# Bias as a contraction row, centre tiles split evenly, eight more one-hot groups kept in DRAM

### What does this kernel compute?

```python
keys = [_morton_key(q), _morton_key(qt), _hilbert_key(q), _hilbert_key(qt)]
inds_list = [argsort(k) for k in keys]              # four orders of the 512 points
...
for inds in inds_list:                              # windows of K = 10 neighbours in each order
    neigh = gather(feats, inds)
    gf = concatenate([broadcast_to(center, (B, N, k, C)), neigh - center], axis=-1)
...
scores = einsum('bihd,bjhd->bhij', qh, qh) / sqrt(32)   # 10 x 10 for each point and head
out = einsum('bhij,bjhd->bihd', softmax(scores), qh)
fused = out @ W_lin.T + b_lin
...
h = einsum('oc,bnkc->bonk', W_conv, fused)
h = lrelu(instance_norm(h, (2, 3))).max(axis=-1)
```

### What was edited?

The bias is no longer added by a matmul of a row of ones in `centre`. The values have one more partition, which holds the bias, and the transposed weights one more partition, which holds ones; so the product of a step adds it. `centre` treats one half of its tiles in each of its two steps, where before the first step did the bias and the first matmul of all tiles, and the second step the second matmul of all tiles. Groups 8 to 15 of the first half's one-hots are stored to DRAM in steps 1 to 8 of the first pass and read back in steps 12 to 19 of the second, in place of being made again by VectorE in steps 14 to 21 of the second pass; the sorting order of the stages ends there at step 13. On TensorE, the transposes stay late for one step longer after a sorting stretch.

```diff
+CONTRACT = COLS + SPAN + 1
+KEPT = 24
...
-        "c_points": np.tile(np.pad(ind, ((0, SPAN - G), (0, 0))), (1, BH)).astype(np.float32),
+        "c_points": np.tile(np.concatenate([ind, np.zeros((SPAN - G, ROWS)), np.ones((1, ROWS))]), (1, BH)).astype(np.float32),
...
-        atT = sb("atT", [COLS + SPAN, 2, BH * ROWS], F32)
+        atT = sb("atT", [CONTRACT, 2, BH * ROWS], F32)
-        val = sb("val", [COLS + SPAN, SLOTS, BH * 64], F32)
+        val = sb("val", [CONTRACT, SLOTS, BH * 64], F32)
...
-                if close and t < STEPS and sorting(p, t):
+                if close and t < STEPS:
                     close(p, t, (p + t) % 2)
         def sorting(p, t):
-            return p < 2 and 6 <= t < 6 + NT * BH
+            return p == 0 and 6 <= t < 6 + NT * BH or p == 1 and 6 <= t < 14
+        def late_turn(p, t):
+            return t < STEPS and (sorting(p, t) or sorting(p, t - 1))
...
+        MADE = 3 * NT * BH - 8
...
-            def perm_in(j):
-                n = 3 * NT * BH + j
+            def perm_in(i):
+                n = MADE + i
                 sp.wait_ge(S["sorted_psum"], n - 7)
-                sp.wait_ge(S[f"perm_out{n % 8}"], 32)
+                sp.wait_ge(S[f"perm_out{n % 8}"], 48)
...
+                if p == HALVES and t < SLOTS:
+                    bias_in(1, s % SLOTS)
+            def bias_in(l, slot):
+                sp.dma_start(val[CONTRACT - 1:CONTRACT, slot, 0:BH * OUTS[l]].rearrange("p (a c) -> p a c", c=128),
+                             window(bias[l][:, :], 0, [[0, BH * OUTS[l] // 128], [1, 128]])).then_inc(S[f"bias_in{slot}"], 16)
...
                         if p == 0 and t == 9 + j:
-                            perm_out(j)
+                            perm_out(8 + j)
                         if p == 2 and t == (j if j < 8 else j + 4):
-                            perm_in(j)
+                            perm_in(8 + j)
+                    if p == 0 and 1 <= t < 9:
+                        perm_out(t - 1)
+                    if p == 1 and 12 <= t < 20:
+                        perm_in(t - 12)
...
                 def sort(b, nt):
-                    if q < 3:
+                    if n < MADE:
                         pe.wait_ge(S["onehot"], n + 1)
...
                 def centre(g, part):
-                    if part == 0:
-                        nc.tensor.matmul(bank[7][:, :], ones[:, :], window(bias[l][:, :], 0, [[0, 4], [1, 128]]),
-                                         start=True, stop=False, skip_group_check=True)
-                    for i in range(tiles):
+                    for i in range(tiles // 2 * part, tiles // 2 * (part + 1)):
                         n = slice(128 * (tiles * g + i), 128 * (tiles * g + i) + 128)
-                        f, weights = ((cen32[:, n], wcen[l]), (F[:, n], wdif[l]))[part]
-                        ins = nc.tensor.matmul(bank[7][:, w * i:w * i + w], f, weights[:, :], start=False, stop=part == 1,
-                                               skip_group_check=True)
+                        nc.tensor.matmul(bank[7][:, w * i:w * i + w], cen32[:, n], wcen[l][:, :], start=True, stop=False)
+                        ins = nc.tensor.matmul(bank[7][:, w * i:w * i + w], F[:, n], wdif[l][:, :], start=False, stop=True)
...
             def step(p, t, k):            # TensorE
-                if t >= STEPS or not sorting(p, t):
+                if not late_turn(p, t):
                     behind(turn, p, t - 3, 1 - k)
             def close(p, t, k):
-                behind(turn, p, t - 3, 1 - k)
+                if late_turn(p, t):
+                    behind(turn, p, t - 3, 1 - k)
...
             def close(p, t, k):           # VectorE
-                behind(exp_factor, p, t - 2, k)
+                if sorting(p, t):
+                    behind(exp_factor, p, t - 2, k)
...
-                    for j in range(NT * BH):
+                    for j in range(NT * BH if p == 0 else 8):
                         plan.setdefault(6 + j, []).append(lambda j=j: one_hots(p + 1, j))
```

More of the change, by code:

```diff
@@ L116, in build @@
         split_dram = nc.dram_tensor("split_scratch", (2, 2, B * N), F32, kind="Internal").ap()
-        perm_dram = nc.dram_tensor("perm_scratch", (NT * BH, 128, M * N), F16, kind="Internal").ap()
+        perm_dram = nc.dram_tensor("perm_scratch", (KEPT, 128, M * N), F16, kind="Internal").ap()
         value_dram = [nc.dram_tensor(f"value_scratch{q}", (HEADS + 1, SW, BH * OUTS[PASSES[q][1]]), F32, kind="Internal").ap()
@@ L139, in build @@
         bias = [sb(f"bias{l}", [1, 128], F32) for l in range(2)]
-        ones = sb("ones", [1, 128], F32)
         eps_col = sb("eps_col", [128, 1], F32)
@@ L272, in build @@
             "x_main edge_done x_ready sc_ready mx_done shifted e_ready sum_done r_ready a_ready aT_psum aT_sb "
-            "y_psum ymax_done z_pad z_out0 z_out1 "
+            "y_psum ymax_done z_pad bias_in0 bias_in1 bias_in2 bias_in3 z_out0 z_out1 "
             "var_ready std_ready "
@@ L507, in perm_out @@
             def perm_out(j):
-                n = NT * BH + j
+                n = 8 + j
                 sp.wait_ge(S["onehot"], n + 1)
@@ L512, in perm_out @@
                     .then_inc(S[f"perm_out{n % 8}"], 16)
-            def perm_in(j):
-                n = 3 * NT * BH + j
+            def perm_in(i):
+                n = MADE + i
                 sp.wait_ge(S["sorted_psum"], n - 7)
-                sp.wait_ge(S[f"perm_out{n % 8}"], 32)
-                sp.dma_start(perm[:, n % 8, :, :].rearrange("p m r -> p (m r)"), perm_dram[j])\
+                sp.wait_ge(S[f"perm_out{n % 8}"], 48)
+                sp.dma_start(perm[:, n % 8, :, :].rearrange("p m r -> p (m r)"), perm_dram[i])\
                     .then_inc(S[f"perm_in{n % 8}"], 16)
@@ L541, in window_in @@
                 freed(sp, s, "y_psum", SLOTS)
-                sp.dma_start(val[:, s % SLOTS, 0:w], value_dram[p][:, G * t:G * t + SPAN, :])\
+                sp.dma_start(val[0:CONTRACT - 1, s % SLOTS, 0:w], value_dram[p][:, G * t:G * t + SPAN, :])\
                     .then_inc(S[f"value_in{s % SLOTS}"], 16)
+                if p == HALVES and t < SLOTS:
[3 more added lines that the diff above has]
+                             window(bias[l][:, :], 0, [[0, BH * OUTS[l] // 128], [1, 128]])).then_inc(S[f"bias_in{slot}"], 16)
             def ffn_weights(k):
@@ L561, in attention_weights @@
                 sp.dma_start(causal, d["c_causal"]).then_inc(S["bind_in"], 16)
+            sp.wait_ge(S["fold_taken"], 4)
+            for slot in range(SLOTS):
+                bias_in(0, slot)
             for i in range(M * BH):
@@ L612, in _ @@
             for k in range(2):
-                pool.dma_start(atT[COLS:COLS + SPAN, k, :], d["c_points"]).then_inc(S["masks"], 16)
+                pool.dma_start(atT[COLS:CONTRACT, k, :], d["c_points"]).then_inc(S["masks"], 16)
             for q in range(len(PASSES)):
@@ L930, in sort @@
                     n = NT * (BH * q + b) + nt
-                    if q < 3:
+                    if n < MADE:
                         pe.wait_ge(S["onehot"], n + 1)
                     else:
-                        pe.wait_ge(S[f"perm_in{n % 8}"], 16 * ((n - 3 * NT * BH) // 8 + 1))
+                        pe.wait_ge(S[f"perm_in{n % 8}"], 16 * ((n - MADE) // 8 + 1))
                     if b >= 2 and nt == 0:
@@ L1187, in products @@
                 pe.wait_ge(S[f"value_in{s % SLOTS}"], 16 * (s // SLOTS + 1))
+                if p % HALVES == 0 and t < SLOTS:
+                    pe.wait_ge(S[f"bias_in{s % SLOTS}"], 16 * (l + 1))
                 freed(pe, s, "ymax_done")
@@ L1239, in _ @@
             v.memset(zero_col[:, :], 0.0)
-            v.memset(ones[:, :], 1.0)
             link(v.memset(eps_col[:, :], EPS))
@@ L1425, in one_hots @@
                     dve.wait_ge(S["sorted_psum"], n - 7)
-                if NT * BH + 8 <= n < 2 * NT * BH + 8:
-                    dve.wait_ge(S[f"perm_out{n % 8}"], 16 * ((n - NT * BH) // 8))
+                if 16 <= n < 40:
+                    dve.wait_ge(S[f"perm_out{n % 8}"], 16 * ((n - 8) // 8))
                 for m in range(M):
```

### What did one profiled run look like?

The page is one execution under the profiler, slowest core; times in us unless marked ns, Lnnn a source line. Parts: engine busy times, 40 slices in busy tenths (PEclk is TensorE's granted clock), DMA queues, the critical chain, the costliest instruction groups (busy, mean ns, idle before and its releaser), DMA issues.

```text
span 635.0 us, 15652 instructions
## 1 busy us (share of the span) xinstructions
PE 500.4 (79%) x5307; PEld 319.5 (50%) x5312; DVE 484.8 (76%) x1566; ACT 346.9 (55%) x741; POOL 380.9 (60%) x460
## 2 busy tenths in 40 slices
PE   1777773659878977898798689999777877987967
PEld 1632330236434745464466456667655555655645
DVE  7887599947997756979875696788579688878852
ACT  7459894843574644534455464546445364565242
POOL 9530595055556867646577675777576978876100
PEclk9999996977997988889899999999998787998979
DMA  3200431230754342122016375853634521111000
GB/s 82 35 18 22 156 102 26 49 93 27 257 220 156 104 89 46 33 61 65 18 44 155 79 241 159 241 165 102 152 82 144 173 68 34 50 42 43 15 0 34
DMA packets 51470, 58.42 MB, mean 92 GB/s; under 512 B 8406, under 2 KB 41084, under 8 KB 51368
## 3 DMA queue, kind: packets, MB, share of 16 engines
q1 hardware_dynamic: 39892, 49.45, 27.6%
q10 hardware_dynamic: 10464, 7.77, 3.9%
q0 software_dynamic: 1040, 0.24, 0.3%
HBM read 32.64 MB, written 17.19 MB: 78 GB/s over the span
## 4 chain that ended last, share of the span: by engine, by line
POOL 35%; issue 20%; PE 19%; DVE 16%; SPq 4%; DMA 3%; ACT 2%; POOLq 0%; DVEq 0%; ACTq 0%
POOL xq L665 18%; POOL at L683 14%; DVE arena L1409 4%; PE bank L1179 3%; PE bank L1191 3%; DVE arena L1430 3%; PE bank L1159 2%; PE bank L1005 2%; SPq L411 2%; PE bank L1151 1%; DMA arena<-split_scratch 1%; PE bank L1014 1%; PE bank L1021 1%; ACT atT L890 1%; PE bank L1167 1%
## 5 line engine op out<-in xcount | busy, mean ns | idle before, releaser
L683 POOL TENSOR_TENSOR at<-ex,rs 120x336 f32<-120x336 f32 x172 | 130.5, 758 | 141.0 <-DVE rs L1552 140.0
L665 POOL TENSOR_TENSOR xq<-arena 128x480 f16<-128x480 f32 x172 | 177.8, 1034 | 26.3 <-ACT arena L753 20.4
L882 ACT ACTIVATE ex<-bank 120x336 f32<-120x336 f32 x172 | 77.4, 450 | 184.3 <-PE bank L1167 121.7
L1541 DVE TENSOR_REDUCE mx<-bank 120x16 bf16<-120x336 f32 x172 | 85.3, 496 | 99.5 <-PE bank L1159 98.9
L1179 PE MATMUL bank<-ident,at 120*84 120x120 f32 x688 | 108.9, 284 | 29.4 <-POOL at L683 28.9
L890 ACT COPY atT<-bank 84x480 f32<-84x480 f32 x172 | 95.3, 554 | 34.8 <-PE bank L1179 34.1
L1191 PE MATMUL bank<-atT,val 105*32 105x120 f32 (+1 forms) x1376 | 95.2, 292 | 20.0 <-ACT atT L890 13.1
L1179 PEld LDWEIGHTS bank<-ident,at 120*84 120x84 f32 x688 | 73.1, 127 | 60.2 <-POOL at L683 53.0
L1159 PE MATMUL bank<-arena,xq 128*128 128x84 f16 x1376 | 89.8, 212 | 11.9 <-DMA arena<-arena 5.6
L1159 PEld LDWEIGHTS bank<-arena,xq 128*128 128x128 f16 x1376 | 77.3, 103 | 28.2 <-POOL xq L665 12.4
L1545 DVE TENSOR_REDUCE sm<-ex 120x16 f32<-120x336 f32 x172 | 84.7, 492 | 0.0
(11 more groups left out here) (207 smaller groups left out, 639.0 us busy)
## 6 DMA issues: line engine op xcount, KB each, us to landing
val<-value_scratch SPq DMA_DIRECT2D x86, 105.0 KB
perm_scratch<-arena SPq DMA_DIRECT2D x16, 512.0 KB, 3.4
arena<-perm_scratch SPq DMA_DIRECT2D x16, 512.0 KB, 7.6
val<-value_scratch SPq DMA_DIRECT2D x86, 52.5 KB
arena<-split_scratch SPq DMA_DIRECT2D x8, 512.0 KB, 5.4
arena<-arena SPq DMA_DIRECT2D x48, 66.0 KB
value_scratch<-stage ACTq DMA_DIRECT2D x10, 256.0 KB, 4.9
arena<-FX SPq DMA_DIRECT2D x32, 64.0 KB, 2.0
```

The lines of the kernel that those rows point to most:

```text
L665: ins = g.tensor_tensor(out, src, cen, ALU.subtract)
L683: g.tensor_tensor(by_head(at[0:ROWS, k, :]), by_head(ex[0:ROWS, k, :]), spread(heads(rs[0:ROWS, k, :]), SPAN), ALU.mult).then_inc(S["a_rea ...
L882: nc.scalar.activation(ex[0:ROWS, k, :], bank[k][0:ROWS, 0:BH * COLS], ACT.Exp, scale=HEAD_SCALE)\
L1541: v.tensor_reduce(heads(mx[0:ROWS, k, :]), score_columns(k), AX.X, ALU.max).then_inc(S["mx_done"], 1)
```

### What were the times without the change?

| | before |
|---|---|
| time, median of 3 runs | 637.05 us (636.95 to 637.36) |
| profiled execution, its time | 636.79 us |
| profiled execution, its span | 635.0 us |
| TensorE busy | 500.4 us (79%) |
| VectorE busy | 484.8 us (76%) |
| GpSimd busy | 380.9 us (60%) |
| ScalarE busy | 346.9 us (55%) |
| one-hots (`tensor_scalar`, VectorE) | 192 instructions, 65.0 us busy |
| mean granted clock of TensorE | 0.933 |

### What happened to the run time?

New time over old: 0.9732, so faster.

| | before | after |
|---|---|---|
| time, median of 4 runs each | 637.2 us (636.95 to 640.62) | 617.94 us (613.65 to 621.78) |
| ratio after / before | | 0.9732, 95% interval 0.9685 to 0.9778 |
| profiled execution: time, span | 636.79, 635.0 us | 621.78, 620.0 us |
| mean granted clock of TensorE | 0.933 | 0.923 |

The kernel is faster: by 17 us by the ratio (0.0268 x 637.2), by 19 us by the two medians. The profiled execution of after is the slowest of its four, so the two traces differ by only 15 us. These are the windows of after that answer to the earlier trace rows and to the other stretches in which the two kernels differ: steps 8 and 9 of the first pass (centre), steps 8 to 13 of the second (centre), steps 14 to 21 of the second (the one-hots taken out), steps 9 to 12 of the third (centre). Columns as in the earlier trace rows.

A forecast was written before the change was run, and what follows sets the result against it. Each step was taken to end late on another engine, VectorE bounding the second pass's later sorting steps, so costs went stage by stage: 4 + 3.2 + 2 = 9 us gained, so 628 us, range 622.5 to 634.

The forecast's parts named there:

- The one-hots: Second pass, eight steps rid of four one-hots each (1.70 us a step): gain at most 5.4 us, booked as 4.
- the floor of a step: Second pass's sorting steps without one-hots: TensorE, which keeps its sort, bounds a step at 2.27 us, against 2.92 before.
- clock that a denser TensorE might lose: Steps without one-hots: 4 us booked of at most 5.4; the next window ran at granted clock 0.81.
- The bias: Bias matmuls: 3.2 us for two on the second pass's chain of waits, about 2 us for three others in the loop.
- The extra contraction row: Step products, where the added row brings in the bias: costs no TensorE columns.
- The even split: Centre tiles: takes the peak from the first step; no size of its own.
- The late transposes: One transpose put late per sorting stage: small either way, no size booked.
- way to the other side: Eight added stores crowd first-pass value windows, TensorE clock about 0.8 through the rest of the second pass: about 639 us; slower 0.06.

The follow-up runs named there:

- the first four experiments: Late transposes, bias row with even split, or kept one-hots alone on the kernel before; bias matmul put back on the kernel after: 633.47, 627.73, 627.22, 625.29 us.

### Why was the prediction wrong?

The direction was right, the size was not: 628 us with a range of 622.5 to 634 was forecast, and 617.94 us was measured. Nearly all of the gain comes from two causes of about equal size. Removing the bias matmul (with the even split of the centre tiles) alone gave 627.73 us against 635.0, that is 7 to 8 us; keeping the eight groups of one-hots alone gave 627.22 us, 7 to 8 us; the late transposes alone 633.47 us, 1.5 to 1.9 us and not clear of zero. Together that is 17 us, as the whole by its ratio; by the medians the whole gave 19.

**The one-hots: the mechanism was right, the term was booked at 4 us and measured 7.57 us in its eight steps** (23.55 to 15.98 us), and about 7 us on the total when made alone. Two things were mis-sized. First, the floor of a step, that is the time which TensorE needs for it when VectorE no longer bounds it. The prediction divided TensorE's busy time by the steps of a stretch in which TensorE had waits between its groups (19.44 us over 8.6 steps, 2.27 us) and took that for what a step needs. But a group's record holds its full length, while the next group, when nothing holds it up, starts before that record ends. A step in the trace before in which TensorE was never held up shows it (start us, us, engine, line):

```profile
284.01 0.61 PE L940 MATMUL bank<-arena,fT 128*32 128x512 f16 x8
284.55 0.61 PE L1179 MATMUL bank<-ident,at 120*84 120x120 f32 x4
285.00 0.32 PE L1151 MATMUL bank<-inner_mask,rows_ind 128*128 128x336 bf16 x1
285.15 0.51 PE L1159 MATMUL bank<-arena,xq 128*128 128x84 f16 x8
285.50 0.31 PE L1167 MATMUL bank<-mx,neg_ident 120*128 120x336 bf16 x1
285.81 0.41 PE L1191 MATMUL bank<-atT,val 105*32 105x120 f32 x8
286.04 0.62 PE L940 MATMUL bank<-arena,fT 128*32 128x512 f16 x8
```

From sort to sort it is 2.03 us, though the six records between add up to 2.77 us. The eight steps show the same: in both kernels TensorE has 224 matmuls there, and they kept it busy for 17.60 us with waits between them and for 15.71 us without. The eight steps without one-hots took 2.00 us each (15.98 / 8), that is 0.92 us less than 2.92 and not the 0.65 to 0.67 of the prediction. The Trainium skill, "TensorE: Matmul & The Clock Gate", Part 2, "Step-by-step: what each phase is for", gives the same picture: the drain of one matmul overlaps the filling for the next, so a stream costs less per matmul than a single one. Second, 1.4 us were taken off for clock that a denser TensorE might lose; it was busy for 15.71 of 15.98 us at a granted clock of 1.00.

**The bias: booked at 3.2 + 2 = 5.2 us, measured 9.35 us in the centre steps between the two traces and 7.7 us with the matmul alone put back into the kernel after** (625.29 us, ratio 0.9844 against 0.9732, about 7 us on the total). The prediction priced the matmuls' own records, one of them at the lower clock (2.07 us; 1.12 us at full clock), three at 1.4 us each, where those of the third pass took 1.12. That is about right where the clock holds. In the third pass, at 1.00 in all traces, the centre steps took 13.42 us with the two bias matmuls and 10.88 to 11.32 without. With only the one-hots kept, the trace happened to hold full clock in all centre steps, and there they took 39.43 us against 34.70 without the bias matmul: 4.7 us. The rest, 3 to 4.7 us, goes with the clock, for which the prediction had no term here: with the bias matmul it was below full in the centre steps of the first two passes in three of four traces (0.61 and 0.83 before, 0.79 and 0.92 with late transposes alone, 0.78 and 0.84 with the matmul put back), without it in none of the four but for one 0.98. All work in those steps was then longer, not the bias alone. That the bias matmul itself sets off the fall is not shown: in the second pass of the kernel before, the transposes ahead of the first bias matmul were already slow (0.88 us for four, against 0.61). How much of this share the kernel keeps is open too: over the whole execution the time at the lower clock level was 85 us in the trace before and 95 us in the trace after, 58 us in the fastest run after.

The extra contraction row costs nothing, as forecast: eight product matmuls took 0.41 us with 105 rows and 0.41 us with 106. That a bias of one row had cost as much as a full tile is in the trace too: at 278.69 us of the kernel before, its 2 x 512 columns on one row took 1.12 us, and the 4 x 256 columns on 128 rows behind it 1.13 us. The Trainium skill says the like of 32 rows in "TensorE: Matmul & The Clock Gate", section "Why this matters for your kernels": a matmul on 32 rows takes the time of one on 128. The even split, which the prediction credited with the relief of the first step, has no share: with the old split put back the centre steps took 34.52 us against 34.73, and the kernel 618.31 us, ratio 0.973.

**The late transposes: called "small either way", and small on the total, but not always in their steps.** At the end of the sorting steps the early transposes waited 1.29 us for GpSimd with products and sort behind them, and in the kernel before the clock fell there in both passes: the three steps behind took 8.85 and 8.82 us. With the transposes late they took 5.78. Where the clock held, the loss in the first pass was only 0.43 us (undone in the kernel after: 6.21 against 5.78 us, at 1.00). In the second pass these steps took 6.21 us with the one-hots kept, late transposes or not. So there the gain, 2.6 us against the kernel before and 1.4 against the 7.59 us of the kernel with the bias matmul removed alone, comes with the kept one-hots, of which the prediction counted only the eight steps.

**The prediction's way to the other side, added stores that crowd the value windows and a clock of 0.8 through the second pass, did not come.** The stores belong to steps 1 to 8 of the first pass. From the start of the loop to its centre steps it took 25.10 us before and 26.01 after; with the bias matmul removed alone, which adds no stores, it took 26.32, and with the stores, in the kernel after with the matmul put back, 25.55. This length goes with the granted clock, not with the stores. In this order (start and end, us, busy us of TensorE, its weight loads, VectorE, ScalarE and GpSimd, granted clock, DMA share, GB/s):

```profile
126.46:151.56 25.10, 15.46 (x178) 9.92 (x179) 15.66 (x47) 11.76 (x21) 14.62 (x21) 0.86 0.25 69
...
125.93:151.94 26.01, 17.51 (x180) 11.58 (x181) 15.76 (x47) 11.73 (x21) 14.65 (x20) 0.74 0.57 200
...
126.84:153.16 26.32, 17.45 (x180) 11.54 (x181) 15.76 (x47) 11.72 (x21) 14.64 (x20) 0.74 0.24 65
...
126.81:152.36 25.55, 17.00 (x178) 11.14 (x179) 15.66 (x47) 11.76 (x21) 14.66 (x20) 0.80 0.58 203
```

Steps 10 to 21 of that pass took 36.19 us before and 36.21 after. In the second pass the clock stayed at 1.00 from step 8 to step 24. A lower clock did appear after the change, but in those first steps and at the ends of the passes: 121.45 us at the ends in the profiled execution against 114.44 before. Five of the other six kernels took 115.0 to 117.3 us at the ends and one 121.25; it follows none of the parts. It is why the gains of the steps, 22.6 us in the two traces, are not all found in the total.

### What carries over to other kernels?

Read an engine's floor from starts in a step where it is never held up (2.03 us here), not from its busy time in a stretch with waits (2.27 us): the records of a waiting engine include what overlaps once it is packed. Where TensorE is the bound and its clock is in play, a small matmul can cost more than its own record (here 4.7 us in its steps at full clock, 7.7 and 9.4 us where the clock fell too); look for traces of the same steps at both clock levels before pricing it. A gain of clock in one stretch is not yet a gain of the kernel: sum up the time at the lower level over the whole execution (85 us before, 58 to 95 us after, here). An order that puts a waiting group in front of ready ones cost 0.43 us here where the clock held, and about 3 us where it fell behind the wait.

### What was not expected of the hardware?

The granted clock does not fall at the same places from kernel to kernel. After 1.28 us without a matmul, waiting for GpSimd, TensorE went on at full clock in the kernel with only the one-hots kept,

```profile
283.79 0.61 PE L1185 MATMUL bank<-ident,at 120*84 120x120 f32 x4 [1.28 <-POOL at L689]
```

and after 1.29 us it was at the lower level in the kernel before, with the same groups behind it (312.64 us, 1.02 us for the same four transposes). One kernel's times spread too: 613.65 to 621.78 us for the kernel after, with mean granted clocks of 0.953 in the fastest and 0.923 in the slowest, and 630.26 to 638.77 us for the kernel before, as it was timed beside the first four experiments. What sets these falls was not found.
